# Later small transfers, kept weight halves, four more split output blocks and no zero multiplications in an eight-layer cross-attention kernel

**Profile.** The page is one execution under the profiler, slowest core; times in us unless marked ns, Lnnn a source line. Parts: engine busy times, 40 slices in busy tenths (PEclk is TensorE's granted clock), DMA queues, the critical chain, the costliest instruction groups (busy, mean ns, idle before and its releaser), DMA issues.

```text
span 317.9 us, 3975 instructions; the slowest of 8 cores (312.2 to 317.9 us)
## 1 busy us (share of the span) xinstructions
PE 302.0 (95%) x1407; PEld 176.5 (56%) x1407; DVE 195.8 (62%) x325; ACT 131.3 (41%) x254; POOL 10.0 (3%) x17
## 2 busy tenths in 40 slices
PE   7889999939999999999999999999999999999995
PEld 5344544525566535544465655757444766677864
DVE  5128226866995583447678776755139988656662
ACT  4421332245422441463565544622346455435531
POOL 1000100000131001000000000000000000000010
PEclk9999999978999999999999999999999999999999
DMA  5999999999999967978666775725998646000000
GB/s 138 296 343 291 341 315 333 345 307 203 315 349 320 308 216 286 296 283 260 225 200 244 263 244 171 270 110 152 279 336 328 236 170 229 0 0 2 1 0 33
DMA packets 12111, 71.83 MB, mean 226 GB/s; under 512 B 1478, under 2 KB 2246, under 8 KB 4156
## 3 DMA queue, kind: packets, MB, share of 16 engines
q1 hardware_dynamic: 12080, 71.57, 68.2%
q10 hardware_dynamic: 12, 0.01, 0.1%
HBM read 71.32 MB, written 0.26 MB: 225 GB/s over the span
## 4 chain that ended last, share of the span: by engine, by line
PE 65%; DMA 12%; SPq 7%; DVE 6%; issue 5%; ACT 4%; DVEq 0%; ACTq 0%
PE bank L1103 26%; DMA w_ring<-in_w 12%; PE bank L1075 7%; PE bank L1069 7%; PE bank L1082 7%; PE o_banks L1327 5%; PE bank L1171 4%; SPq L372 3%; PE bank L1312 2%; ACT w_high L410 2%; PE bank L1302 2%; PE bank L1337 2%; DVE w_low L712 2%; PE o_banks L1237 1%; SPq L351 1%
## 5 line engine op out<-in xcount | busy, mean ns | idle before, releaser
L1103 PE MATMUL bank<-w_ring,oT 128*128 128x512 f32 x144 | 66.7, 599 | 0.1
L712 DVE TENSOR_TENSOR w_low<-w_ring,w_high 128x2048 fp32r<-128x2048 f32 x24 | 54.9, 2290 | 15.1 <-ACT w_high L410 15.1
L1103 PE MATMUL bank<-w_ring,l_rows 128*128 128x512 f32 x128 | 59.1, 600 | 0.9 <-DVEq L793 0.5
L410 ACT ACTIVATE w_high<-w_ring 128x1024 fp32r<-128x1024 f32 x48 | 47.9, 1050 | 5.9 <-DMA w_ring<-in_w 5.9
L1103 PEld LDWEIGHTS bank<-w_ring,oT 128*128 128x128 f32 x144 | 25.5, 190 | 25.5 <-issue 24.3
L1103 PEld LDWEIGHTS bank<-w_ring,l_rows 128*128 128x128 f32 x128 | 22.9, 190 | 25.9 <-issue 23.5
L464 ACT ACTIVATE qT<-bank 128x512 f32<-128x512 f32 x25 | 14.8, 593 | 43.0 <-PE bank L1171 43.0
L506 ACT ACTIVATE s_sb<-s_sb 128x256 f32<-128x256 f32 (+1 forms) x24 | 11.7, 489 | 29.6 <-DVE s_sb L950 29.5
L1103 PE MATMUL bank<-w_ring,cT 128*128 128x512 f32 x48 | 22.7, 594 | 1.0 <-DMA w_ring<-in_w 1.0
L1171 PEld LDWEIGHTS bank<-identity,rows 128*128 128x128 f32 x128 | 15.9, 140 | 11.3 <-issue 9.0
L1327 PE MATMUL o_banks<-pT,v 64*128 64x256 f32 (+1 forms) x96 | 20.1, 424 | 0.6 <-ACT pT L517 0.6
(11 more groups left out here) (160 smaller groups left out, 372.0 us busy)
## 6 DMA issues: line engine op xcount, KB each, us to landing
w_ring<-in_w SPq DMA_DIRECT2D x62, 1024.0 KB, 8.8
w_ring<-in_w SPq DMA_DIRECT2D x4, 512.0 KB, 9.0
packed<-in_packed SPq DMA_DIRECT2D x1, 512.0 KB, 25.1
up_F<-in_upF SPq DMA_DIRECT2D x2, 256.0 KB, 20.1
bias_F<-in_biasF SPq DMA_DIRECT2D x2, 256.0 KB, 24.2
gate_w<-in_gF SPq DMA_DIRECT2D x1, 504.0 KB, 19.0
up_F<-in_upF SPq DMA_DIRECT2D x1, 448.0 KB, 24.1
x<-in_x SPq DMA_DIRECT2D x1, 256.0 KB, 2.8
```

The costliest lines, as they stand in the source:

```text
L410: nc.scalar.activation(high_area(n)[:, half], ring[n % RING][:, half], ACT.Copy).then_inc(w_hi, 1)
L712: nc.vector.tensor_tensor(low_area(n), ring[n % RING][:, :], high_area(n).bitcast(F32), ALU.subtract).then_inc(w_lo, 1)
L1103: ins = nc.tensor.matmul(dst, lhs(c), w[:, c, :], start=first and c == 0, stop=last and c == KC - 1)
```

**Old kernel.**

| | us |
|---|---|
| device time, median of 3 (lowest, highest) | 319.4 (319.23, 319.46) |
| device time of the profiled execution | 320.57 |
| its span on the slowest core (core 3) | 317.9 |
| spans of all cores | 312.2 to 317.9 |
| TensorE busy | 302.0 (95%) |
| VectorE, ScalarE busy | 195.8 (62%), 131.3 (41%) |
| read from HBM | 71.32 MB |

**Computes.**

```python
# x (16, 64, 512) float32, ctx_4096 (16, 64, 512); _layernorm has no weights, eps 1e-5
x = x + _L0_xattn_ref(_layernorm(x), ctx, ...)     # one head of 512, RMS-normed q and k, values are the normed features
x = x + _L0_ffn_ref(_layernorm(x), ...)            # x @ base_W.T + top-2 of 28 experts of rank 8
x = x + _L1_xattn_ref(_layernorm(x), ctx, ctx, mask, wq, wk, wv, wo, 0)   # 32 heads of 128, 8 key heads, rotary
x = x + _L1_ffn_ref(_layernorm(x), packed, scale, var_mask, bias)         # 4-bit weights (512, 512)
x = x + _L2_xattn_ref(_layernorm(x), ctx, mask, Wq, Wk, Wv, Wo, q_norm_w, k_norm_w)   # 32 heads, RMS norm of each head
x = x + _L2_ffn_ref(_layernorm(x), router_w, A, B)                        # top-2 of 4 experts of rank 16
x = x + _L3_xattn_ref(_layernorm(x), ctx, Wq, Wk, Wv, Wo)                 # keys and values of [ctx, x], 4 key heads
x = x + _L3_ffn_ref(_layernorm(x), W_base, b_base, A_w, B_w, router_w, cores)
return x
...
# _L3_xattn_ref
hidden_states = jnp.concatenate([context, latents], axis=1)
q = (latents @ Wq).reshape(b, q_len, N_KV_HEADS, N_GROUPS, HEAD_DIM)     # Wq 512 x 4096
k = (hidden_states @ Wk).reshape(b, kv_len, N_KV_HEADS, HEAD_DIM)        # Wk, Wv 512 x 512
v = (hidden_states @ Wv).reshape(b, kv_len, N_KV_HEADS, HEAD_DIM)
attn = softmax(jnp.einsum('bqhgd,bkhd->bhgqk', q, k) * HEAD_DIM ** -0.5)
return jnp.einsum('bhgqk,bkhd->bqhgd', attn, v).reshape(b, q_len, 4096) @ Wo
```

**Modification.**

- The STREAM loses the second copies of L3's Wk and Wv. Their context blocks stay in the ring and in their high and low buffers until the products with x, now split (`dense_kept`), have used them too.
- Wo blocks 0 and 1 of L2 and L3 become split blocks, so 4 more; a fifth high buffer lies over `packed`, `scale16`, `mask_words` and `m1` once these have been used.
- In L1 the splitting of the query blocks is spread over other steps (q5 at step 4 and not 3, and so on), and VectorE makes each low part behind the probabilities of the step and not ahead of its scores.
- The constants, the packed L1 feed-forward weights, the small matrices of the experts and the biases are transferred later in the stream.
- The ten multiplications of zeros at the start go; only the first block is still loaded in two halves.
- L2's values go to the sum bank; in attention, `output` is issued within the queries' product; the fold of the experts of F3 comes after the last turn of x.

```diff
@@ -69,8 +69,6 @@
     for i in range(STEPS):
         if i < GROUPS:
             out.append((lay, "q", i))
-        if lay == "L3" and i == 0:
-            out += [("L3", "k", "x"), ("L3", "v", "x")]
         if lay == "L2" and i in VALUE_STEPS:
             out.append(("L2", "v", VALUE_STEPS.index(i)))
         if 0 <= i - LAG_O:
@@ -84,20 +82,15 @@
 STREAM += [("L3", "k", "ctx"), ("L3", "v", "ctx")] + layer_blocks("L3") + [("F3", "base")]
 
 
-def weight_of(block):
-
-    return block[:2] if block[0] == "L3" and block[1] != "q" and block[1] != "o" else block
-
-
-WEIGHTS = list(dict.fromkeys(weight_of(b_) for b_ in STREAM if b_[0] != "F1"))
+WEIGHTS = [b_ for b_ in STREAM if b_[0] != "F1"]
 F1_BLOCK = STREAM.index(("F1", "base"))
-RING, HIGH = 10, 4
+RING = 10
+HIGH_L1, HIGH = 4, 5
 ROWS_IN = 6
 ROW_LOW = 32
-FIRST_ZEROS, MORE_ZEROS = 8, 2
-HALVED = 2
+HALVED = 1
 PLAIN_QUERIES = 4
-SPLIT_OUTPUTS = {"L1": (), "L2": (4, 5, 6), "L3": (4, 5, 6, 7)}
+SPLIT_OUTPUTS = {"L1": (), "L2": (0, 1, 4, 5, 6), "L3": (0, 1, 4, 5, 6, 7)}
 
 
 def native(block):
@@ -106,22 +99,46 @@
         return block[0] == "L0" or block[2] < PLAIN_QUERIES
     if block[1] == "o":
         return block[2] not in SPLIT_OUTPUTS[block[0]]
-    return block[1] == "base" and block[0] != "F3" or block[2:] == ("x",) or block[0] in ("L0", "L1") or block[:2] == ("L2", "v")
+    return block[1] == "base" and block[0] != "F3" or block[0] in ("L0", "L1") or block[:2] == ("L2", "v")
 
 
 SPLITTED = [b_ for b_ in STREAM if not native(b_)]
 
-SPLIT_AT = {("L1", i_): ("L1", "q", i_ + 2) for i_ in range(PLAIN_QUERIES - 2, GROUPS - 2)}
-SPLIT_AT.update({(lay_, i_): (lay_, "q", i_ + PLAIN_QUERIES) for lay_ in ("L2", "L3") for i_ in range(GROUPS - PLAIN_QUERIES)})
-SPLIT_AT.update({(lay_, g_): (lay_, "o", g_) for lay_ in ("L2", "L3") for g_ in (4, 5, 6)})
-SPLIT_AT.update({("L1", 8): ("L2", "k", 0), ("L1", 9): ("L2", "k", 1), ("L2", 8): ("L3", "k", "ctx"), ("L2", 9): ("L3", "v", "ctx")})
-SPLIT_AT["L3", 8] = ("L3", "o", 7)
-SPLIT_AT["L3", 9] = ("F3", "base")
+
+def named(lay, *names):
+
+    return [(lay, n_[0], n_[1:] if n_[1:] == "ctx" else int(n_[1:])) for n_ in names]
+
+
+SPLIT_AT = {("L1", 2): named("L1", "q4"), ("L1", 4): named("L1", "q5"), ("L1", 5): named("L1", "q6"), ("L1", 6): named("L1", "q7"),
+            ("L1", 8): named("L2", "k0"), ("L1", 9): named("L2", "k1"),
+            ("L2", 8): named("L3", "kctx"), ("L2", 9): named("L3", "vctx"), ("L3", 8): named("L3", "o7"), ("L3", 9): [("F3", "base")]}
+for lay_ in ("L2", "L3"):
+    for i_, names_ in enumerate((("q4", "o0"), ("q5",), ("o1",), ("q6",), ("q7",), ("o4",), ("o5",), ("o6",))):
+        SPLIT_AT[lay_, i_] = named(lay_, *names_)
+SPLIT_AT["L2", 0], SPLIT_AT["L2", 1], SPLIT_AT["L2", 2] = named("L2", "q4"), named("L2", "o0"), named("L2", "q5", "o1")
+assert [b_ for at_ in sorted(SPLIT_AT) for b_ in SPLIT_AT[at_]] == SPLITTED
+
+
+def high_slots():
+
+    slots, last = [], {}
+    for m_, block_ in enumerate(SPLITTED):
+        late_ = block_ in (("L2", "k", 0), ("L2", "k", 1)) or block_[0] == "L1"
+        free_ = [k_ for k_ in range(HIGH_L1 if late_ else HIGH)]
+        slots.append(min(free_, key=lambda k_: last.get(k_, -1)))
+        last[slots[-1]] = m_
+    return slots
+
+
+HIGH_SLOTS = high_slots()
+BEFORE_IN_SLOT = [max([k_ for k_ in range(m_) if HIGH_SLOTS[k_] == HIGH_SLOTS[m_]], default=None) for m_ in range(len(SPLITTED))]
 BLOCK = KC * D
 
 
 
-DENSE = [b_ for b_ in STREAM if b_[1] in ("k", "q", "v")]
+DENSE = [b_ for b_ in STREAM if b_[1] in ("k", "q", "v") and b_[:2] != ("L2", "v")]
+DENSE[DENSE.index(("L3", "q", 1)):DENSE.index(("L3", "q", 1))] = [("L3", "k", "x"), ("L3", "v", "x")]
 
 GATES = ["F0", "F2", "F3"]
 for f_, before_ in (("F0", ("L1", "v", 0)), ("F2", ("L3", "k", "ctx")), ("F3", ("L3", "q", GROUPS - 1))):
...
@@ -283,12 +305,16 @@
                 return wo_done, nth(OUTS, (block_[0], block_[2]))
             if block_[1] == "base":
                 return summed(block_[0])
+            if block_[:2] == ("L2", "v"):
+                return values_full, block_[2] + 1
+            if block_ in (("L3", "k", "ctx"), ("L3", "v", "ctx")):
+                return dense_full, nth(DENSE, ("L3", block_[1], "x"))
             return dense_full, nth(DENSE, block_)
 
         HALVES = [slice(0, BLOCK // 2), slice(BLOCK // 2, BLOCK)]
 
         def high_area(n):
-            return high[SPLITTED.index(STREAM[n]) % HIGH][:, :]
+            return high[HIGH_SLOTS[SPLITTED.index(STREAM[n])]][:, :]
 
         def low_area(n):
 
...
@@ -337,7 +363,7 @@
             sp.dma_start(x[:, :], a["x"]).then_inc(s_x, 16)
             sp.dma_start(c_nat, a["ctx"]).then_inc(s_ctx, 16)
             for n, name in enumerate(STREAM):
-                if name == ("L1", "k", 0):
+                if name == ("L1", "k", 1):
                     sp.dma_start(cst[:, :], a["cst"]).then_inc(s_cst, 16)
                 if name == ("F0", "base"):
                     sp.dma_start(gate_w[:, :], a["gF0"]).then_inc(s_gate, 16)
@@ -346,11 +372,11 @@
                 if name == ("L1", "q", 2):
                     sp.dma_start(m1[:, :], a["m1"]).then_inc(s_mask, 16)
                     sp.dma_start(m2[:, :], a["m2"]).then_inc(s_mask, 16)
-                if name == ("L1", "o", 0):
+                if name == ("L1", "q", 6):
                     sp.dma_start(packed[:, :], a["packed"]).then_inc(s_f1, 16)
                     sp.dma_start(scale16[:, :], a["scale16"]).then_inc(s_f1, 16)
                     sp.dma_start(mask_words[:, :], a["mask8"]).then_inc(s_f1, 16)
-                if name == ("L1", "o", 2):
+                if name == ("L2", "q", 2):
                     sp.dma_start(up["F2"][:, :], a["upF2"]).then_inc(s_up, 16)
                     sp.dma_start(up["F3"][:, :], a["upF3"]).then_inc(s_up, 16)
                     sp.dma_start(cores[:, :], a["cores"]).then_inc(s_up, 16)
@@ -358,15 +384,16 @@
                     f = F2 if name[0] == "L1" else F3
                     sp.wait_ge(dense_full, nth(DENSE, ((F0 if f is F2 else F2).name, "gate")))
                     sp.dma_start(gate_w[:, 0:KC * f.down], a["g" + f.name]).then_inc(s_gate, 16)
-                if name == ("L1", "o", 3):
+                if name == ("L1", "o", 5):
                     sp.wait_ge(dense_full, nth(DENSE, ("L0", "q")))
                     sp.dma_start(bias_rows["F1"][:, :], a["biasF1"].partition_broadcast(P)).then_inc(s_bias[0], 16)
+                if name == ("L2", "q", 3):
                     sp.dma_start(bias_rows["F3"][:, :], a["biasF3"].partition_broadcast(P)).then_inc(s_bias[1], 16)
                 if n == F1_BLOCK:
                     continue
                 if n >= RING:
                     sp.wait_ge(*used(n - RING))
-                src, rest = a["w"][WEIGHTS.index(weight_of(name))], HALVES[1] if n < HALVED else slice(0, BLOCK)
+                src, rest = a["w"][WEIGHTS.index(name)], HALVES[1] if n < HALVED else slice(0, BLOCK)
                 if n < HALVED:
                     sp.dma_start(ring[n][:, HALVES[0]], src[:, HALVES[0]]).then_inc(first_half[n], 16)
                 sp.dma_start(ring[n % RING][:, rest], src[:, rest]).then_inc(loaded[n % RING], 16)
@@ -404,8 +431,10 @@
                 m = SPLITTED.index(STREAM[n])
                 if j == 0:
                     act.wait_ge(loaded[n % RING], 16 * slot_loads(n))
-                if j == 0 and m >= HIGH:
-                    act.wait_ge(*used(STREAM.index(SPLITTED[m - HIGH])))
+                if j == 0 and BEFORE_IN_SLOT[m] is not None:
+                    act.wait_ge(*used(STREAM.index(SPLITTED[BEFORE_IN_SLOT[m]])))
+                if j == 0 and HIGH_SLOTS[m] >= HIGH_L1:
+                    act.wait_ge(x_added, nth(SUMS, "L1"))
                 half = HALVES[j]
                 nc.scalar.activation(high_area(n)[:, half], ring[n % RING][:, half], ACT.Copy).then_inc(w_hi, 1)
 
...
@@ -873,7 +906,6 @@
                                                    op0=ALU.add, op1=ALU.mult).then_inc(f1_ready, 1)
 
 
-            nc.vector.memset(xT[0].bitcast(F32), 0.0).then_inc(x_zeroed, 1)
             nc.vector.memset(row_parts.bitcast(F32), 0.0).then_inc(rows_zeroed, 1)
             dve.wait_ge(ident_made, 1)
             nc.vector.tensor_tensor(picks[0:2 * ROW_LOW, :], identity[0:2 * ROW_LOW, 0:4], identity[0:2 * ROW_LOW, ROW_LOW:ROW_LOW + 4],
@@ -972,30 +1004,33 @@
                         if LAG_O < i < GROUPS:
                             for n in split_in(lay, i - 1):
                                 low_w(n)
+                        if i < GROUPS and i - LAG_O < LAG_O and i - LAG_O in SPLIT_OUTPUTS[lay]:
+                            low_o((lay, i - LAG_O))
                         if i <= GROUPS:
                             shift_scores((lay, i - LAG_S))
                             if i < GROUPS:
                                 take_rows((lay, "q", i))
                             probabilities((lay, i - LAG_S))
```

(87 more changed lines are left out.)

**Predicted.** The prediction took TensorE to bound the kernel, busy for 302.0 of 317.9 us. Its sum was 319.4 - 4.9 - 3.5 - 3.7 + 0.6 + 1.5 = 309.4 us, between 306.0 and 314.0.

**After the run.** Faster: a run takes 1.2% less time than it did.

The changed kernel takes 316.0 us (median of 8 executions, 314.98 to 317.84) where the kernel before takes 319.5 us beside it; the ratio is 0.9883 with a 95% interval of 0.9841 to 0.9926. It is 1.2% faster, a third of the forecast gain, and outside the forecast range. Because the clock differs from die to die and from execution to execution, I call an execution undisturbed when its two dies took the same time within 1% and none of its cores had a mean granted clock of 0.95 or less, and I also give the median span of the cores at a full clock, which here means a mean granted clock of at least 0.993.

The account below looks back on a forecast made before the run.

Parts of the forecast that it names:

- The step that failed: the clock: Core 3's mean clock of 0.989, 3.5 us of 317.9, was put down to the idle stretch and expected to go.
- the rival named, new waits in L2 and L3: Early L2 and L3: additional splits delay scores some 2 us per block, four times; about 321 us; chance of slower 0.03.
- The L1 wait: Middle of L1: TensorE's wait for scores behind a late weight block was expected to go, 4.9 us.
- Six blocks at 0.61 us each: Four outputs and L3's keys and values of x: split instead of native, 0.61 us saved each, 3.7 us.
- The 1.5 us set aside for new waits: Four more blocks on ScalarE and VectorE, nearly full early in L3, were to cost perhaps 1.5 us.
- The cold array: First block, without zeros: four records at twice 0.43 us cost 1.7 us more, partly hidden behind weight waits; 0.6 us counted.

**Why the prediction was wrong.**

**The main cause.** The forecast was 309.4 us, the measured time 316.0. The work got shorter about as forecast: cores that kept their full clock (a mean of at least 0.993) took 312.4 to 312.8 us before and 307.4 after (medians), 5.2 us less. What is missing went to the granted TensorE clock. In the timed executions every core of the changed kernel had a mean clock of 0.959 to 0.991 and lost 7.2 to 8.0 us of clock (medians of the two dies), most of it in stretches at 0.81 during dense products, some 15 us long on one die and 4 to 8 us on the other. The same program shows what they cost: on a second chip, in one execution, the die with the stretches took 311.9 us (clock 0.974) and the other 307.5 (0.996). On a third chip, in executions without them, the changed kernel with the four extra split outputs undone took 310.8 us and with the zeros back 310.3 and 310.6, where the kernel before took 317.4; the unaltered changed kernel did not run on that chip, but its full-clock cores elsewhere (307.4 us) match these variants (307.0 and 307.4).

**The step that failed: the clock.** The prediction read a mean clock of 0.989 on the slowest core, called it 3.5 us, put it down to the idle stretch in L1 and took it to be won, so its sum ends at a full clock. The half-clock stretch did go with the wait: 3.4 us of clock had been lost behind it. In its place the cores of the changed kernel lost 7.2 to 8.0 us (medians), and core 3, which lost 8.6 in L1, L2 and L3 (each from the addition of the layer before to its own), took 4.7 us longer there than a core at full clock. A sum that ends at a clock of 1.000 on the slowest of eight cores assumes that nothing else lowers it, and one profile, in which no core went to 0.81, was all there was for it. The range of 306 to 314 us had no room for that, and the rival named, new waits in L2 and L3, was not the one that mattered most. Its 321 us does not come out of its own terms either: 319.4 and 8 less 3.7 is 323.7.

**The rest of the sum came out partly by luck.** It was made for core 3, which took 317.9 us. With the stages of a full clock that core would have come to about 307.7 us, 10.2 less, against 10.0 forecast. But the parts are others: L1 gave 7.7 us, where wait and clock were to give 8.4; L2 and L3 gave 1.3 and 1.4, where six blocks less new waits were to give 2.2; the head of the kernel lost nothing, where 0.6 was to be lost, and the last stage lost 0.2. A loss at the split outputs and a gain that was not counted, both told below, offset each other.

**What brings the stretches.** It stays open; what the runs show is where they come. It is mostly a matter of the die: on two chips one die lost 6 to 10 us and the other 1 to 4, for the kernel before the change as well (7.3 and 6.3 us on the prone dies, those where the stretches come). A third chip had no stretches in its undisturbed executions, but in each of its others two or more cores ran at a mean clock of 0.86 to 0.95, mostly 0.91 (160 us on end at 0.81 in one trace), again for the kernel before too, in six of seven. It is not the missing L1 wait: on one prone die the kernel before lost 6.3 us with its wait and 5.6 with only the wait removed, and the changed kernel with its L1 part undone, which brings back a wait of 1.3 us, lost 10.1. It is not the zeros or the four splits alone either, since the stretches stay when either is undone on a prone chip (10.3 and 8.8 us), and the kernel before with only its L1 part changed shows two of them in one trace, at 54 to 72 and 232 to 250 us, with no other part of the change in it. The kernels with the rest of the change lost more on prone dies, 8.4 to 10.3 us against 5.6 to 7.3 by the medians, but single executions overlap, so that the change draws more of them is not shown, nor which part of it would (the kept halves, the other order of the attention, L2's values in another bank). Nor is it known whether the profiled execution of the kernel before, with no core at 0.81, came from the same chip as the timed ones of the changed kernel.

**Not all of the clock is paid.** Core 3 of the changed kernel lost 8.6 us of clock in L1, L2 and L3 (three stretches of 2.9) but took only 4.7 us more there than a full-clock core (2.3, 1.8 and 0.6). In L3 TensorE also waits for VectorE, whose split of a block takes 2.29 us at either clock, and a slower TensorE meets that wait later. A pair of runs on one die bears this out: with the four outputs split a stretch in L3 cost 0.5 us, and with them native, where less waits for VectorE, the same stretch cost 2.5.

**The L1 wait: right in kind, too large for the typical core.** 4.9 us was read from the slowest core. The waits of the eight cores in that place were 1.9 to 4.9 us. With only the L1 part changed, full-clock cores took 309.7 us against 312.8, so 3.1 us. With only the L1 part undone they took 311.7 against 307.4, but only 2.2 of these 4.3 us lie in L1 (76.8 against 74.6); about 1.6 are a half clock in the last stage, which all eight cores of its trace had.

**Six blocks at 0.61 us each: wrong for the four outputs.** A split instead of a native product was forecast to save 0.61 us each time, so the four outputs were to bring 2.4 us. At a full clock the L2 stage took 80.0 us with them and 79.2 without, the L3 stage 83.6 and 83.0: 1.5 us lost instead. TensorE's work in L2 and L3 fell by 0.6 and 0.5 us only, and its idle time rose from 0.2 to 1.6 us and from 0.4 to 1.6: in L2 each split costs VectorE 2.29 us and two in a row (4.49 us) used up its slack. The 1.5 us set aside for new waits was a little over half of the 2.6 that came. On a die with the stretches the splits did pay: L3 took 84.2 us with them and 85.4 without, and the device time was 316.7 us with them and 317.5 without, though single executions overlap.

**A gain that was not counted.** Without the four splits, but with all the rest, L2 took 79.2 us and L3 83.0, against 81.4 and 85.1 with the L1 part alone: 2.2 us less in each, and in L1 74.6 against 75.5. In L3 the kept halves were forecast to give 1.2 of it. In L2 no block changed between these two. Two waits of TensorE, 0.5 us for VectorE and 0.6 for the turned probabilities, went, and its busy time for the same 404 records fell from 80.3 to 79.0 us. The order of the attention and the bank of L2's values did change, which the prediction had left out of the sum; which of them gave it was not isolated.

**A loss that was not counted.** With only the L1 part changed, and in the kernel before, the last stage took 9.1 us on all cores of the traces. With the rest of the change it took 9.3, and 10.6 to 10.9 on 30 of 64 cores, where TensorE ran at half clock for 3.4 us behind short waits. The changed kernel does its expert fold after the last turn of x there; that this is the cause was not tested.

**The cold array: right in kind, dearer than counted.** Dropping the zeros was to cost 1.7 us in the first block, 0.6 of it seen. The first block's eight records took 6.18 us on core 3, where they had taken 4.41 with the wait for the second half between them: 1.8 us. With the zeros put back, L0 was added at 27.1 us instead of 28.4 on one chip (medians of the cores), 1.3 us earlier, and the kernel took 1.0 us less. Yet L0 was added at 28.24 us before and 28.30 after on core 3. With the L1 part alone, which also moves the constants later, it was added at 26.5 and 26.8 (medians) where the kernel before has 27.9, so the later transfers probably gave it back; these are different chips, and it was not isolated.

**What to carry to other kernels.**

When a kernel on all cores has TensorE over 95% busy, the granted clock is a term of its own in its time: look at it core by core, in windows, in more than one execution, and give the forecast a case in which a die runs part of the time at 0.81. Work that is taken off TensorE and given to VectorE pays only where VectorE has slack at that very step; count the slack before the next instruction that TensorE needs, not the share of the stage. A wait read on the slowest core is the upper end of what its removal can give: read the same wait on the other cores (1.9 to 4.9 us here), since one of them may be the slowest afterwards.

**What the hardware showed unexpectedly.**

TensorE shows a third value of its granted clock here, 0.81 of full. Stretches of it mostly last about 15 us on a prone die and 4 to 8 us on the other, can begin at the same place of the kernel on all cores of a die (80, 140 and 232 us on the four of die 0), and end while TensorE stays busy. One of 15 us takes 2.9 us of clock, of which a stage of this kernel paid 0.5 to 2.5. They came on both dies of the chip of the timed run and on two others mostly on one die.

The cores of a die do not always go down together. On a third chip cores 0 and 1 ran at 0.81 from 52 to 212 us and took 332 us, while cores 2 and 3 of the same die stayed at 1.00 and took 309 and 310; in another trace cores 0 and 1 had a stretch at 88 to 104 us that cores 2 and 3 had not.
